# Recommender head on one core: rate indices packed into the constants, director tail folded into the mixed chunk

## The chip, the cores and the metric

One core of one Trainium2 chip. The metric is device time in microseconds of one launch, as the median of several runs. The kernel before takes 213.87 us (three runs, 213.67 to 214.27).

## What is computed

There are 2048 rows. Each has a rate index (0 to 5) and three multi-hot rows of 0/1 integers over 25 genres, 2186 directors and 8030 actors. The reference, cut to what matters:

```python
def _multihot_emb(idx_int, W):
    x = idx_int.astype(jnp.float32)
    emb = jnp.einsum('bv,ev->be', x, W)
    return emb / jnp.sum(x, axis=1, keepdims=True)
rate_emb = emb_rate[rate_idx]
genre_emb = _multihot_emb(genre_idx, W_genre)
director_emb = _multihot_emb(director_idx, W_director)
actors_emb = _multihot_emb(actors_idx, W_actor)
feats = jnp.concatenate((rate_emb, genre_emb, director_emb, actors_emb), axis=1)
return jnp.einsum('bf,ef->be', feats, W_lin) + b_lin
```

The embedding width is 64; everything arrives as 32-bit integers or floats.

## The kernel before

**Stream.** The vocabulary entries lie on partitions, in 80 chunks of 128 entries: 17 director chunks, one mixed chunk (94 odd actors on partitions 0 to 93, 25 genres from partition 96) and 62 actor chunks. A slab is 40 chunks for one tile of 128 batch rows, so there are 16 tiles of 2 slabs, 32 slabs in all. GpSimd issues each slab as a DMA that casts int32 to bf16 (`load`, L188) into a ring of eight slots. The first eight loads go out at once; load n from n = 8 on waits (`wait_free`, L196) until TensorE has used slab n-8 and VectorE has checked it. The next-to-last slab is loaded in two halves (L206), the last in five parts (L210). Ten directors are left over; their 10 rows of 2048 come by a separate GpSimd DMA, `tail_bf` (L191), issued between load 0 and load 1.

**Constants.** SyncE issues, in this order, the first part of the weights (L155), `small` (L156: three 128x128 blocks of the linear layer, mostly half zeros; the rate part; the rate table), the rest of the weights (L157) and the rates, copied to six partitions from one row of 2048 (L158). The output goes out on the same queue at the end (L165).

**Preparation.** TensorE multiplies the weights into the linear layer in eleven groups (L437); ScalarE (L222, L218) and VectorE (L278, L269) split each product into three bf16 terms of `w_parts`. VectorE then turns the rates into one-hot rows: five operations over 6x2048 elements (L286 to L295), each behind the one before.

**Main loop.** For each tile TensorE starts with the ten odd directors (L450), then runs the 80 chunks (L421, 193 moving columns: three terms and a column of ones that counts). The slab's 17 director chunks and the genres go to the bank `dirgen`, the rest to `acts`. After slab 0 it multiplies the one-hot rows by the rate table (L484) for all tiles. VectorE keeps the OR of all slabs in `seen` (L339), a test that all entries are 0 or 1; L300 does this for the tail. At the end that test must be complete (L357 to L385, ScalarE L235, TensorE L489) before the branch that would redo everything for other integers is passed over.

**Order.** Each engine's program is a hand-written list with semaphore waits; nothing is scheduled at run time. The waits that the change touches are: VectorE on `rate_landed` (L284), TensorE on `onehot_ready` (L481) and `small_landed` (L424).

Of the kernel before, what the change touches and what calls it, by code (L numbers as in the profile page):

```python
# [26 lines left out]
GENRE_AT = 96  # L27
# [6 lines left out]
assert CHUNKS % SLAB == 0 and ACT_TAIL <= GENRE_AT and GENRE_AT + GENRES <= P and SHARED < HALF  # L34
# [20 lines left out]
SMALL_COLS = BLOCKS * 2 * E + 2 * E + RATES  # L55
# [4 lines left out]
def rec_head(nc, x_stream, x_dirtail, rate, w_pairs, small, out):  # L60
    with ExitStack() as ctx:  # L61
# [17 lines left out]
        rate_wrap = rate_i[:, :].bitcast(F32)  # L79
        row_no_i = sb("row_no_i", [RATES, 1], I32)  # L80
        row_no = sb("row_no", [RATES, 1], F32)
        small_sb = sb("small_sb", [P, SMALL_COLS], F32)
        at = BLOCKS * 2 * E
        lin_block = small_sb[:, 0:at].rearrange("p (g n) -> p g n", g=BLOCKS)
# [20 lines left out]
        wide_tail_raw = ring_words[0:DIR_TAIL, 3, 0:P]  # L105
# [13 lines left out]

        landed = [sem(f"x_landed_{r}") for r in range(RING)]  # L120
# [3 lines left out]
        tail_landed, rate_landed, small_landed = sem("tail_landed"), sem("rate_landed"), sem("small_landed")  # L124
# [26 lines left out]
        @block.sync  # L151
        def _(sp):
            sp.sem_inc(wide_free, 1)
            w_flat = w32[:, :, :].rearrange("p s v -> p (s v)")
            sp.dma_start(w_flat[:, 0:first_cols], w_pairs[:, 0:first_cols]).then_inc(w_landed[0], 16)  # L155
            sp.dma_start(small_sb[:, :], small).then_inc(small_landed, 16)  # L156
            sp.dma_start(w_flat[:, first_cols:], w_pairs[:, first_cols:]).then_inc(w_landed[1], 16)  # L157
            sp.dma_start(rate_i[:, :], rate[:, :].broadcast_to([RATES, BATCH])).then_inc(rate_landed, 16)  # L158

            rows = out.rearrange("(p b) e -> p b e", b=NB)
            for i, (lo, hi) in enumerate(((0, NB - 1), (NB - 1, NB))):
                sp.wait_ge(dg_merged, 2 * hi)
                sp.wait_ge(act_merged, hi)
                sp.dma_start(rows[:, lo:hi], out_sb[:, lo:hi, :]).then_inc(out_done[i], 16)  # L165
            sp.wait_ge(verdict, 1)
            is_wide = sp.value_load(wide[0:1, 0:1], min_val=0, max_val=1)
            for i in range(2):
                sp.wait_ge(out_done[i], 16)
            with sp.If(is_wide == 1):  # L170
                with sp.Fori(0, NB) as q:
                    sp.wait_ge(wide_merged, past(3 * q))
                    sp.dma_start(wide_tail_raw, x_dirtail[:, bass.ds(q * P, P)]).then_inc(wide_tail_landed, 16)
                    with sp.Fori(0, SLABS) as s:
# [5 lines left out]
                    sp.wait_ge(wide_merged, past(3 * q + 3))  # L180
                    sp.dma_start(rows[:, bass.ds(q, 1)], out_sb[:, 0:1, :]).then_inc(wide_stored, 16)
                    sp.wait_ge(wide_stored, 16 * q + 16)
                    sp.sem_inc(wide_free, 1)

        @block.gpsimd
        def _(pool):
# [4 lines left out]
            nc.gpsimd.dma_start(tail_bf[:, :], x_dirtail[:, :]).then_inc(tail_landed, 16)  # L191
            nc.gpsimd.iota(row_no_i[:, :], [[0, 1]], base=0, channel_multiplier=1).then_inc(rate_step, 1)
# [60 lines left out]
        def _(dve):  # L253
            dve.sem_inc(wide_merged, 1)
            nc.vector.memset(seen[:, :], 0).then_inc(zeroed, 1)
            nc.vector.memset(minus_one[:, :], -float(ONE_BITS))
            nc.vector.memset(ones_f[:, :], 1.0)
            nc.vector.memset(onehot[:, :], 1.0)
            nc.vector.memset(w_parts[:, :, ONES:ONES + 1], 1.0).then_inc(constants, 1)
            dve.wait_ge(constants, 1)  # L260
            nc.vector.memset(w_parts[GENRE_AT:P, W_STREAM + SHARED, ONES:ONES + 1], 0.0)
            for start in range(0, GENRE_AT, 32):
                fixed = nc.vector.memset(w_parts[start:start + 32, W_GENRE, ONES:ONES + 1], 0.0)
            fixed.then_inc(constants, 1)
# [8 lines left out]
            nc.vector.tensor_copy(rate_table[0:RATES], acts[0][0:RATES, 0, 0:E]).then_inc(table_ready, 1)  # L273
# [142 lines left out]
        def _(pe):  # L416
# [26 lines left out]
            for q in range(NB):  # L443
# [6 lines left out]
                mm(dg_q, 0, tail_bf[:, q * P:(q + 1) * P], W_DIRTAIL, True, rows=DIR_TAIL)  # L450
# [42 lines left out]
            with pe.If(pe.value_load(wide[0:1, 0:1], min_val=0, max_val=1) == 1):  # L493
                def wide_chunk(region, t, weights, start=False, stage=wide_x, rows=P):
                    return nc.tensor.matmul(region[:, t, 0:E + 1], stage, weights[0:rows], start=start, stop=False, skip_group_check=True)
# [6 lines left out]
                with pe.Fori(0, NB) as q:  # L502
                    pe.wait_ge(wide_merged, past(3 * q))
                    pe.wait_ge(wide_tail_conv, q + 1)
                    wide_chunk(dg[0], 0, wide_fixed[:, 0, :], True, wide_tail, DIR_TAIL)
# [3 lines left out]
                    wide_wait(q, SHARED)  # L509
                    wide_chunk(dg[0], 1, wide_fixed[:, 1, :])  # L510
# [7 lines left out]
def _layout(a, np):  # L518
# [6 lines left out]
    x[full_d:full_d + ACT_TAIL] = a["r_actors_idx"][:, full_a:].T  # L525
    x[full_d + GENRE_AT:full_d + GENRE_AT + GENRES] = a["r_genre_idx"].T
# [5 lines left out]
    w[W_DIRTAIL, :, 0:DIR_TAIL] = a["L0_rec_W_director"][:, full_d:]  # L532
# [35 lines left out]
```

## Time and profile before

| | |
|---|---|
| median of 3 runs | 213.87 us (213.67 to 214.27) |
| the profiled execution | 214.03 us |
| its span in the profile | 212.2 us |
| mean granted TensorE clock | 0.885 of full speed |
| busy share of the span: PE / DVE / ACT / POOL | 72% / 69% / 8% / 10% |
| DMA moved | 45.72 MB written, mean 215 GB/s |
| HBM read | 86.97 MB, 412 GB/s over the span |

How to read it: an engine's busy share is an average over stages. The DMA share is the busy share of the core's 16 DMA engines; where two packets of an engine overlap it can pass 1. The span leaves out what lies around the program's own instructions; the time of a run holds it.

### The profile page before, as it was taken

Reading aid. Unit: us, or ns where it says so; the run is one execution under the profiler, and the core shown is the slowest. Engines: PE = TensorE matmul, PEld = TensorE weight load, DVE = VectorE, ACT = ScalarE, POOL = GpSimd, SP = SyncE. Lnnn points to the kernel's source line nnn. Section 1 sums busy time; section 2 is a strip of 40 time slices with the busy share of each in tenths; the row PEclk is TensorE's granted clock in tenths of the full one; section 3 lists DMA queues with packets and bytes.
Section 4 is the critical chain, followed back from the end, with each engine's and each line's share of the span. In section 5 each row is a group of like instructions: output and inputs, shape, how many; then the busy total and the mean of one; then the engine's idle time right before and its main releaser. Section 6 shows DMA issues by size and latency. Waiting matters only on the chain.

```text
span 212.2 us, 3333 instructions
## 1 busy us (share of the span) xinstructions
PE 152.6 (72%) x1436; PEld 141.3 (67%) x1436; DVE 146.3 (69%) x193; ACT 17.9 (8%) x32; POOL 20.5 (10%) x43
## 2 busy tenths in 40 slices
PE   0806955499999999688558556875855877845974
PEld 0706944499999999687547556865754767845862
DVE  6322899947999999985573738567473757637994
ACT  2202870000000000000000000000000000000043
POOL 7100000010101010001000000000014000000000
PEclk9975796556999999969979999698899797999999
DMA  7999999999999999999999999999999999999990
GB/s 204 308 308 223 214 216 215 216 216 216 217 216 217 216 217 214 217 212 218 214 215 216 216 217 216 216 216 216 217 216 216 217 214 216 216 215 206 210 228 18
DMA packets 6106, 45.72 MB, mean 215 GB/s; under 512 B 828, under 2 KB 1084, under 8 KB 2118
## 3 DMA queue, kind: packets, MB, share of 16 engines
q0 software_dynamic: 5360, 41.99, 94.5%
q1 hardware_dynamic: 732, 3.53, 4.4%
q8 instruction: 11, 0.18, 0.3%
q14 instruction: 3, 0.02, 0.0%
HBM read 86.97 MB, written 0.52 MB: 412 GB/s over the span
## 4 chain that ended last, share of the span: by engine, by line
DMA 57%; PE 4%; DVE 2%; POOL 1%; issue 1%; ACT 0%; ACTq 0%; DVEq 0%; POOLq 0%
DMA ring<-x_stream 57%; PE acts L421 4%; DVE seen L339 1%; POOL ring L210 1%; ACT junk L235 0%; DVE sums_dg L304 0%; DVE seen L382 0%; DVE out_sb L316 0%; DVE sums_act L304 0%; PE products L489 0%; DVE inv_dg L303 0%; DVE wide L385 0%; ACTq L61 0%; DVE out_sb L330 0%; DVE out_sb L319 0%
## 5 line engine op out<-in xcount | busy, mean ns | idle before, releaser
L421 PE MATMUL acts<-w_parts,ring 128*128 128x193 bf16 x1008 | 100.7, 262 | 19.9 <-DMA ring<-x_stream 19.7
L339 DVE TENSOR_TENSOR seen<-seen,ring 128x2560 uint32<-128x2560 uint32 x30 | 84.7, 2824 | 40.3 <-DMA ring<-x_stream 39.2
L421 PEld LDWEIGHTS acts<-w_parts,ring 128*128 128x128 bf16 x1008 | 93.4, 104 | 24.8 <-DMA ring<-x_stream 23.2
L421 PE MATMUL dirgen<-w_parts,ring 128*128 128x193 bf16 x288 | 29.9, 260 | 19.4 <-DMA ring<-x_stream 16.8
L421 PEld LDWEIGHTS dirgen<-w_parts,ring 128*128 128x128 bf16 x288 | 25.4, 102 | 22.0 <-DMA ring<-x_stream 18.3
L188 POOL DMA_DIRECT2D ring<-x_stream x30 | 16.0, 540 | 134.6 <-PE acts L421 71.2
L235 ACT ACTIVATE junk<-ring,minus_one 128x1536 bf16<-128x1536 uint16 (+1 forms) x2 | 2.3, 1148 | 156.1 <-DMA ring<-x_stream 156.1
L484 PE MATMUL rates<-small_sb,onehot 7*128 7x64 f32 x32 | 7.1, 418 | 4.2 <-DVE onehot L295 4.2
L484 PEld LDWEIGHTS rates<-small_sb,onehot 7*128 7x128 f32 x32 | 6.9, 326 | 4.6 <-DVE onehot L295 4.6
L437 PE MATMUL rates<-small_sb,w 128*128 128x128 f32 x18 | 4.4, 414 | 7.4 <-DMA w<-w_pairs 7.4
L437 PEld LDWEIGHTS rates<-small_sb,w 128*128 128x128 f32 x18 | 3.9, 315 | 7.7 <-DMA w<-w_pairs 7.7
L304 DVE TENSOR_REDUCE sums_dg<-dirgen 128x128 f32<-128x384 f32 x16 | 8.6, 538 | 0.0
L316 DVE SCALAR_TENSOR_TENSOR out_sb<-sums_dg,inv_dg,rate_terms 128x64 f32<-128x64 f32 x16 | 4.6, 284 | 5.3 <-ACT rate_terms L228 3.7
L278 DVE TENSOR_TENSOR w_rest<-rates,w_parts 128x512 f32<-128x512 f32 (+1 forms) x3 | 1.7, 558 | 8.7 <-ACT w_parts L222 8.6
L269 DVE TENSOR_TENSOR w_parts<-w_rest,w_parts 128x512 bf16<-128x512 f32 (+1 forms) x11 | 7.0, 646 | 0.0
L218 ACT CAST w_parts<-w_rest 128x512 bf16<-128x512 f32 (+1 forms) x11 | 6.5, 593 | 1.7 <-DVE w_rest L278 1.6
L437 PE MATMUL products<-small_sb,w 128*128 128x128 f32 x32 | 5.7, 353 | 0.0
L330 DVE SCALAR_TENSOR_TENSOR out_sb<-sums_act,inv_act,out_sb 128x64 f32<-128x64 f32 x16 | 4.5, 284 | 1.4
L437 PEld LDWEIGHTS products<-small_sb,w 128*128 128x128 f32 x32 | 5.4, 261 | 0.2 <-issue 0.2
L304 DVE TENSOR_REDUCE sums_act<-acts 128x64 f32<-128x192 f32 x16 | 5.4, 338 | 0.0
L319 DVE SCALAR_TENSOR_TENSOR out_sb<-sums_dg,inv_dg,out_sb 128x64 f32<-128x64 f32 x16 | 4.6, 285 | 0.6
L278 DVE TENSOR_TENSOR w_rest<-products,w_parts 128x512 f32<-128x512 f32 x4 | 2.8, 692 | 3.1 <-ACT w_parts L222 2.9
(54 smaller groups left out, 62.6 us busy)
## 6 DMA issues: line engine op xcount, KB each, us to landing
ring<-x_stream POOLq DMA_DIRECT2D x30, 1280.0 KB, 39.5
w<-w_pairs SPq DMA_DIRECT2D x1, 2048.0 KB, 15.8
ring<-x_stream POOLq DMA_DIRECT2D x2, 640.0 KB, 43.8
ring<-x_stream POOLq DMA_DIRECT2D x2, 384.0 KB, 42.1
w<-w_pairs SPq DMA_DIRECT2D x1, 576.0 KB, 4.1
out<-out_sb SPq DMA_DIRECT2D x1, 480.0 KB, 6.1
small_sb<-small SPq DMA_DIRECT2D x1, 259.0 KB, 4.3
ring<-x_stream POOLq DMA_DIRECT2D x1, 256.0 KB, 44.1
```

The source lines that it names most:

```text
L188: nc.gpsimd.dma_start(ring[:, n % RING, :], x_stream[n]).then_inc(landed[n % RING], 16)
L218: nc.scalar.copy(w_parts[:, lo:hi, E:2 * E], w_rest[:, i % 2, 0:hi - lo, :]).then_inc(mid_done, 1)
L269: nc.vector.tensor_tensor(w_parts[:, lo:hi, 2 * E:3 * E], w_rest[:, i % 2, 0:hi - lo, :], w_parts[:, lo:hi, E:2 * E], ALU.subtract).then_i ...
L278: nc.vector.tensor_tensor(w_rest[:, i % 2, 0:hi - lo, :], product_banks[i % 8][:, 0:hi - lo, :], w_parts[:, lo:hi, 0:E], ALU.subtract).the ...
L304: nc.vector.tensor_reduce(sums, region[:, tiles, 0:3 * E].rearrange("p t (k e) -> p t e k", k=3), AX_X, ALU.add).then_inc(summed, 1)
L316: nc.vector.scalar_tensor_tensor(out_sb[:, q, :], sums_dg[:, 0, :], inv_dg[:, 0, :], rate_terms[:, q, :], ALU.mult, ALU.add).then_inc(dg_m ...
L319: nc.vector.scalar_tensor_tensor(out_sb[:, q, :], sums_dg[:, 1, :], inv_dg[:, 1, :], out_sb[:, q, :], ALU.mult, ALU.add).then_inc(dg_merge ...
L330: nc.vector.scalar_tensor_tensor(out_sb[:, q, :], sums_act[:, 0, :], inv_act[:, :], out_sb[:, q, :], ALU.mult, ALU.add).then_inc(act_merge ...
L339: nc.vector.tensor_tensor(seen[:, :], seen[:, :], ring[:, n % RING, :].bitcast(U32), ALU.bitwise_or).then_inc(checked, 1)
L421: return nc.tensor.matmul(region[:, t, 0:MOVING], entries, w_parts[0:rows, slot, 0:MOVING], start=start, stop=False, skip_group_check=True)
L437: last = nc.tensor.matmul(product_banks[i % 8][:, at:at + 2, :].rearrange("p s e -> p (s e)"), w32[:, pair, :], lin_block[:, block_of, :], ...
L484: last = nc.tensor.matmul(rates_ps[:, t, :], onehot[:, t * P:(t + 1) * P], rate_table, start=True, stop=True)
```

## The change

The rates no longer have a transfer of their own: they ride in `small` as 16 integer columns (row p*16+q at partition p, column q). VectorE clamps them there (128x16 elements), compares them with each of the six rates into `hots`, and TensorE multiplies each tile's 128x7 slice by an identity matrix, which gives one-hot rows in four PSUM banks; ScalarE copies them to `onehot`. The identity comes from an iota on GpSimd and a comparison on VectorE.

The linear layer's blocks come without their zeros (three 128x64 instead of three 128x128); VectorE zeroes `lin_block` and ScalarE copies the halves into place. The columns of counts of three weight slots come in `small` as well.

Nine of the ten odd directors move into free partitions 94 to 102 of the mixed chunk, and the genres to 103 to 127. For each tile one more matmul over partitions 64 to 127 of the mixed chunk adds the nine directors to `dirgen`; the separate tail transfer keeps one row of 2048 instead of ten, cut into 16 pieces of 128.

VectorE's zeroing of `seen` moves behind the rates. The product with the rate table uses `spare[0]` instead of `acts[0]`, so group 0 waits for `table_ready`, and groups 4 on wait for `onehot` to leave its banks.

```diff
-SMALL_COLS = BLOCKS * 2 * E + 2 * E + RATES
+HOTS = RATES + 1
+SMALL_COLS = BLOCKS * E + 2 * E + RATES + NB + BLOCKS
...
-        tail_bf = sb("tail_bf", [DIR_TAIL, BATCH], BF16)
-        rate_i = sb("rate_i", [RATES, BATCH], I32)
-        onehot = sb("onehot", [RATES + 1, BATCH], F32)
+        tail_bf = sb("tail_bf", [1, BATCH], BF16)
+        hots = sb("hots", [P, NB, HOTS], F32)
+        onehot = sb("onehot", [HOTS, BATCH], F32)
...
-            sp.dma_start(small_sb[:, :], small).then_inc(small_landed, 16)
+            sp.dma_start(small_raw[:, :], small).then_inc(small_landed, 16)
             sp.dma_start(w_flat[:, first_cols:], w_pairs[:, first_cols:]).then_inc(w_landed[1], 16)
-            sp.dma_start(rate_i[:, :], rate[:, :].broadcast_to([RATES, BATCH])).then_inc(rate_landed, 16)
...
             load(0)
-            nc.gpsimd.dma_start(tail_bf[:, :], x_dirtail[:, :]).then_inc(tail_landed, 16)
-            nc.gpsimd.iota(row_no_i[:, :], [[0, 1]], base=0, channel_multiplier=1).then_inc(rate_step, 1)
+            nc.gpsimd.dma_start(tail_bf[:, :].rearrange("o (c n) -> o c n", n=P), x_dirtail.rearrange("o (c n) -> o c n", n=P)
+                                ).then_inc(tail_landed, 16)
+            nc.gpsimd.iota(steps[:, :], [[1, P]], base=0, channel_multiplier=-1).then_inc(rate_step, 1)
...
+            act.wait_ge(small_landed, 16)
+            act.wait_ge(blocks_zeroed, 1)
+            for half in range(2):
+                lo = half * E
+                nc.scalar.copy(lin_block[lo:lo + E, :, lo:lo + E],
+                               small_sb[lo:lo + E, 0:BLOCKS * E].rearrange("p (g n) -> p g n", g=BLOCKS)).then_inc(blocks_ready, 1)
+            act.wait_ge(hots_mm, 1)
+            for i in range(HOT_BANKS):
+                width = BATCH // HOT_BANKS
+                nc.scalar.copy(onehot[:, i * width:(i + 1) * width], hot_banks[i]).then_inc(onehot_ready, 1)
...
-            nc.vector.memset(seen[:, :], 0).then_inc(zeroed, 1)
+            nc.vector.memset(lin_block[:, :, :], 0.0).then_inc(blocks_zeroed, 1)
+            nc.vector.memset(hots[:, :, :], 1.0).then_inc(rate_step, 1)
...
-            nc.vector.memset(onehot[:, :], 1.0)
...
+            nc.vector.tensor_scalar(identity[:, :], steps[:, :], 0.0, None, ALU.is_equal).then_inc(identity_ready, 1)
+            dve.wait_ge(small_landed, 16)
+            nc.vector.tensor_copy(rate_f[:, :], rate_i).then_inc(rate_step, 1)
...
+            nc.vector.tensor_scalar(rate_wrap[:, :], rate_f[:, :], 0.0, float(RATES - 1), ALU.max, ALU.min).then_inc(rate_step, 1)
+            dve.wait_ge(rate_step, 6)
+            for r in range(RATES):
+                hot = nc.vector.tensor_scalar(hots[:, :, r], rate_wrap[:, :], float(r), None, ALU.is_equal)
+            hot.then_inc(hots_ready, 1)
...
+            for g, slot in enumerate((W_DIRTAIL, W_STREAM + SHARED, W_GENRE)):
+                counting = nc.vector.tensor_copy(w_parts[:, slot, ONES:ONES + 1], counted[:, g, :])
+            counting.then_inc(constants, 1)
+            nc.vector.memset(seen[:, :], 0).then_inc(zeroed, 1)
...
-            dve.wait_ge(rate_landed, 16)
-            dve.wait_ge(constants, 2)
-            nc.vector.tensor_copy(onehot[0:RATES, :], rate_i[:, :]).then_inc(rate_step, 1)
...
-            nc.vector.tensor_scalar(onehot[0:RATES, :], rate_wrap[:, :], row_no[:, 0:1], None, ALU.is_equal).then_inc(onehot_ready, 1)
...
-            seen_tail = seen[0:DIR_TAIL, 0:BATCH // 2]
+            seen_tail = seen[0:1, 0:BATCH // 2]
...
+            pe.wait_ge(identity_ready, 1)
+            pe.wait_ge(hots_ready, 1)
+            for q in range(NB):
+                at = q % HOT_BANKS
+                last = nc.tensor.matmul(hot_banks[q // HOT_BANKS][:, at * P:(at + 1) * P], hots[:, q, :], identity[:, :],
+                                        start=True, stop=True)
+            last.then_inc(hots_mm, 1)
+            pe.wait_ge(blocks_ready, 2)
             pe.wait_ge(w_landed[0], 16)
             for i, (lo, hi) in enumerate(GROUPS):
                 if i >= 8:
                     pe.wait_ge(rest_done, i - 7)
-                if i == 6:
+                if i == 0:
                     pe.wait_ge(table_ready, 1)
+                if i >= 4:
+                    pe.wait_ge(onehot_ready, min(i - 3, HOT_BANKS))
...
+                            mm(dg_q, 0, ring[UPPER:P, slot, j * P:(j + 1) * P], W_DIRTAIL, rows=slice(UPPER, P))
                             mm(dg_q, 1, entries, W_GENRE).then_inc(dg_mm, 1)
...
-                        pe.wait_ge(onehot_ready, 1)
-                        pe.wait_ge(table_ready, 1)
+                        pe.wait_ge(onehot_ready, HOT_BANKS)
```

## Rows read from the trace of the kernel before

**Rows 1.** The page's chain that ended last: shares of the span by engine.

```profile
DMA 57%; PE 4%; DVE 2%; POOL 1%; issue 1%; ACT 0%; ACTq 0%; DVEq 0%; POOLq 0%
```

**Rows 2.** Windows: stretch, its length, busy time per engine, PEclk, DMA share, GB/s.

```profile
2.00:12.00 10.00, 4.51 (x20) 4.01 (x20) 5.98 (x13) 1.72 (x4) 4.24 (x9) 1.00 1.01 308
12.00:20.00 8.00, 2.46 (x11) 2.46 (x12) 0.16 (x1) 0.78 (x2) 0.00 (x0) 0.59 1.05 266
60.00:200.00 140.00, 105.69 (x1080) 98.41 (x1079) 97.37 (x119) 0.00 (x0) 13.71 (x26) 0.93 1.02 215
...
207.00:208.00 1.00, 0.73 (x8) 0.50 (x6) 0.85 (x2) 0.00 (x0) 0.00 (x0) 1.00 0.26 56
208.00:209.00 1.00, 0.74 (x7) 0.52 (x8) 0.25 (x1) 0.81 (x2) 0.00 (x0) 1.00 0.03 4
```

**Rows 3.** The chain of waits in order of time: start us, us, what.

```profile
75.59 33.47 DMA ring<-x_stream
...
114.53 43.22 DMA ring<-x_stream
...
163.75 44.97 DMA ring<-x_stream
...
208.75 0.43 DVE seen L382
```

**Rows 4.** DMA queues: packets, MB, share of 16 engines' span.

```profile
q0 software_dynamic: 5360, 41.99, 94.5%
q1 hardware_dynamic: 732, 3.53, 4.4%
q8 instruction: 11, 0.18, 0.3%
```

**Rows 5.** DMA issues of the touched transfers: KB each, us to landing where shown.

```profile
small_sb<-small SPq DMA_DIRECT2D x1, 259.0 KB, 4.3
...
rate_i<-rate SPq DMA_DIRECT2D x1, 48.0 KB
tail_bf<-x_dirtail POOLq DMA_DIRECT2D x1, 40.0 KB, 15.8
```

**Rows 6.** Timeline of GpSimd: loads 8 and 9 of the stream.

```profile
44.70 0.54 POOL L188 DMA_DIRECT2D ring<-x_stream  x1 [38.38 <-DVE seen L339]
52.83 0.53 POOL L188 DMA_DIRECT2D ring<-x_stream  x1 [7.59 <-PE acts L421]
```

**Rows 7.** Timeline of VectorE: zeroing, the five one-hot steps' first and last, first checks.

```profile
1.45 2.19 DVE L255 MEMSET seen<- 128x2560 uint32 x1 [1.45 <-PEq L562]
...
32.70 1.21 DVE L286 CAST onehot<-rate_i 6x2048 f32<-6x2048 int32 x1
...
38.82 1.27 DVE L295 TENSOR_SCALAR onehot<-rate_i,row_no 6x2048 f32<-6x2048 f32 x1
40.02 1.21 DVE L300 TENSOR_TENSOR seen<-seen,tail_bf 10x1024 uint32<-10x1024 uint32 x1
...
41.33 2.83 DVE L339 TENSOR_TENSOR seen<-seen,ring 128x2560 uint32<-128x2560 uint32 x1
```

**Rows 8.** Timeline of TensorE and ScalarE in the preparation.

```profile
5.64 0.38 PE L425 MATMUL acts<-small_sb 64*6 64x64 f32 x2 [5.64 <-DMA small_sb<-small]
...
5.95 3.78 PE L437 MATMUL products<-small_sb,w 128*128 128x128 f32 x16
...
17.54 3.35 PE L437 MATMUL rates<-small_sb,w 128*128 128x128 f32 x14 [7.39 <-DMA w<-w_pairs]
19.22 0.58 ACT L222 CAST w_parts<-rates 128x512 bf16<-128x512 f32 x1 [8.36 <-PE rates L437]
```

**Rows 9.** Groups of instructions on GpSimd and TensorE: count | busy us, mean ns | idle before.

```profile
L192 POOL IOTA row_no_i<- 6x1 int32 x1 | 0.1, 118 | 0.1
...
L421 PE MATMUL dirgen<-w_parts,tail_bf 10*128 10x193 bf16 x16 | 4.0, 251 | 0.6 <-DVE w_rest L278 0.6
```

**Rows 10.** The page's busy time, share of the span and instructions of each engine.

```profile
PE 152.6 (72%) x1436; PEld 141.3 (67%) x1436; DVE 146.3 (69%) x193; ACT 17.9 (8%) x32; POOL 20.5 (10%) x43
```

More of the change, by code:

```diff
@@ L26 @@
 ACT_TAIL = ACTORS - ACT_CHUNKS * P
-GENRE_AT = 96
+MIXED_DIR = DIR_TAIL - 1
+DIR_AT = ACT_TAIL
+GENRE_AT = DIR_AT + MIXED_DIR
+UPPER = P // 2
 CHUNKS = DIR_CHUNKS + 1 + ACT_CHUNKS
@@ L33 @@
 SHARED = DIR_CHUNKS
-assert CHUNKS % SLAB == 0 and ACT_TAIL <= GENRE_AT and GENRE_AT + GENRES <= P and SHARED < HALF
+assert CHUNKS % SLAB == 0 and GENRE_AT + GENRES == P and DIR_AT >= UPPER and SHARED < HALF
 W_DIRTAIL, W_STREAM, W_GENRE = 0, 1, CHUNKS + 1
@@ L54, with rec_head @@
 DIR_DIR, ACT_ACT, ACT_GEN = 0, 1, 2
-SMALL_COLS = BLOCKS * 2 * E + 2 * E + RATES
+HOTS = RATES + 1
+SMALL_COLS = BLOCKS * E + 2 * E + RATES + NB + BLOCKS
 ONE_BITS = 0x3F80
 REGION = 256
-def rec_head(nc, x_stream, x_dirtail, rate, w_pairs, small, out):
+def rec_head(nc, x_stream, x_dirtail, w_pairs, small, out):
     with ExitStack() as ctx:
@@ L75, in rec_head @@
         w_rest = sb("w_rest", [P, 2, GROUP, E], F32)
-        tail_bf = sb("tail_bf", [DIR_TAIL, BATCH], BF16)
-        rate_i = sb("rate_i", [RATES, BATCH], I32)
-        onehot = sb("onehot", [RATES + 1, BATCH], F32)
[L79 to L84, printed above, removed]
+        tail_bf = sb("tail_bf", [1, BATCH], BF16)
+        rate_f, rate_wrap = sb("rate_f", [P, NB], F32), sb("rate_wrap", [P, NB], F32)
+        hots = sb("hots", [P, NB, HOTS], F32)
+        onehot = sb("onehot", [HOTS, BATCH], F32)
+        steps = sb("steps", [P, P], I32)
+        identity = sb("identity", [P, P], F32)
+        small_raw = sb("small_sb", [P, SMALL_COLS], I32)
+        small_sb = small_raw[:, :].bitcast(F32)
+        at = BLOCKS * E
+        lin_block = sb("lin_block", [P, BLOCKS, 2 * E], F32)
         lin_rate = small_sb[0:E, at:at + E]
@@ L87, in rec_head @@
         emb_t = small_sb[0:E, at + 2 * E:at + 2 * E + RATES]
+        at += 2 * E + RATES
+        rate_i = small_raw[:, at:at + NB]
+        counted = small_sb[:, at + NB:at + NB + BLOCKS].rearrange("p (g o) -> p g o", o=1)
         inv_dg, inv_act = sb("inv_dg", [P, 2, 1], F32), sb("inv_act", [P, 1], F32)
@@ L104, in rec_head @@
         wide_fixed = ring_words[:, 2, 0:2 * (E + 1)].bitcast(F32).rearrange("p (s e) -> p s e", e=E + 1)
-        wide_tail_raw = ring_words[0:DIR_TAIL, 3, 0:P]
+        wide_tail_raw = ring_words[0:1, 3, 0:P]
         wide_tail = wide_tail_raw.bitcast(F32)
@@ L118, in rec_head @@
                          slots(acts[1]), slots(dg[1]), slots(acts[0]), slots(dg[0])]
+        HOT_BANKS = 4
+        hot_banks = [b[0:HOTS, :, :].rearrange("p a e -> p (a e)") for b in product_banks[4:]]
         landed = [sem(f"x_landed_{r}") for r in range(RING)]
@@ L123, in rec_head @@
         w_landed = [sem(f"w_landed_{i}") for i in range(2)]
-        tail_landed, rate_landed, small_landed = sem("tail_landed"), sem("rate_landed"), sem("small_landed")
+        tail_landed, small_landed = sem("tail_landed"), sem("small_landed")
+        blocks_zeroed, blocks_ready = sem("lin_blocks_zeroed"), sem("lin_blocks_ready")
+        identity_ready, hots_ready, hots_mm = sem("identity_ready"), sem("hots_ready"), sem("hots_mm")
         product_mm = sem("product_mm")
@@ L254, in _ @@
             dve.sem_inc(wide_merged, 1)
-            nc.vector.memset(seen[:, :], 0).then_inc(zeroed, 1)
+            nc.vector.memset(lin_block[:, :, :], 0.0).then_inc(blocks_zeroed, 1)
+            nc.vector.memset(hots[:, :, :], 1.0).then_inc(rate_step, 1)
             nc.vector.memset(minus_one[:, :], -float(ONE_BITS))
             nc.vector.memset(ones_f[:, :], 1.0)
-            nc.vector.memset(onehot[:, :], 1.0)
             nc.vector.memset(w_parts[:, :, ONES:ONES + 1], 1.0).then_inc(constants, 1)
+            dve.wait_ge(rate_step, 2)
+            nc.vector.tensor_scalar(identity[:, :], steps[:, :], 0.0, None, ALU.is_equal).then_inc(identity_ready, 1)
+            dve.wait_ge(small_landed, 16)
+            nc.vector.tensor_copy(rate_f[:, :], rate_i).then_inc(rate_step, 1)
+            dve.wait_ge(rate_step, 3)
+            nc.vector.tensor_scalar(rate_wrap[:, :], rate_f[:, :], 0.0, float(RATES), ALU.is_lt, ALU.mult).then_inc(rate_step, 1)
+            dve.wait_ge(rate_step, 4)
+            nc.vector.tensor_tensor(rate_f[:, :], rate_f[:, :], rate_wrap[:, :], ALU.add).then_inc(rate_step, 1)
+            dve.wait_ge(rate_step, 5)
+            nc.vector.tensor_scalar(rate_wrap[:, :], rate_f[:, :], 0.0, float(RATES - 1), ALU.max, ALU.min).then_inc(rate_step, 1)
[3 more added lines that the diff above has]
+            hot.then_inc(hots_ready, 1)
             dve.wait_ge(constants, 1)
[L261 to L264, printed above, removed]
+            for g, slot in enumerate((W_DIRTAIL, W_STREAM + SHARED, W_GENRE)):
+                counting = nc.vector.tensor_copy(w_parts[:, slot, ONES:ONES + 1], counted[:, g, :])
+            counting.then_inc(constants, 1)
+            nc.vector.memset(seen[:, :], 0).then_inc(zeroed, 1)
             def group_lo(i):
@@ L417, in _, with mm @@
             pe.sem_inc(wide_used, 1)
-            def mm(region, t, entries, slot, start=False, rows=P):
-                return nc.tensor.matmul(region[:, t, 0:MOVING], entries, w_parts[0:rows, slot, 0:MOVING],
+            def mm(region, t, entries, slot, start=False, rows=slice(0, P)):
+                return nc.tensor.matmul(region[:, t, 0:MOVING], entries, w_parts[rows, slot, 0:MOVING],
                                         start=start, stop=False, skip_group_check=True)
             pe.wait_ge(small_landed, 16)
-            nc.tensor.matmul(acts[0][0:RATES, 0, 0:E], emb_t, lin_rate, start=True, stop=True).then_inc(table_mm, 1)
+            nc.tensor.matmul(spare[0][0:RATES, 0, 0:E], emb_t, lin_rate, start=True, stop=True).then_inc(table_mm, 1)
+            pe.wait_ge(identity_ready, 1)
[6 more added lines that the diff above has]
+            pe.wait_ge(blocks_ready, 2)
             pe.wait_ge(w_landed[0], 16)
@@ L449, in _ @@
                     pe.wait_ge(dg_merged, 2 * q - 2)
-                mm(dg_q, 0, tail_bf[:, q * P:(q + 1) * P], W_DIRTAIL, True, rows=DIR_TAIL)
+                mm(dg_q, 0, tail_bf[:, q * P:(q + 1) * P], W_DIRTAIL, True, rows=slice(0, 1))
                 for s in range(SLABS):
@@ L493, in _, with wide_chunk @@
             with pe.If(pe.value_load(wide[0:1, 0:1], min_val=0, max_val=1) == 1):
-                def wide_chunk(region, t, weights, start=False, stage=wide_x, rows=P):
-                    return nc.tensor.matmul(region[:, t, 0:E + 1], stage, weights[0:rows], start=start, stop=False, skip_group_check=True)
+                def wide_chunk(region, t, weights, start=False, stage=wide_x, rows=slice(0, P)):
+                    return nc.tensor.matmul(region[:, t, 0:E + 1], stage, weights[rows], start=start, stop=False, skip_group_check=True)
                 def wide_wait(q, c):
@@ L504, in _ @@
                     pe.wait_ge(wide_tail_conv, q + 1)
-                    wide_chunk(dg[0], 0, wide_fixed[:, 0, :], True, wide_tail, DIR_TAIL)
+                    wide_chunk(dg[0], 0, wide_fixed[:, 0, :], True, wide_tail, slice(0, 1))
                     with pe.Fori(0, SHARED) as c:
@@ L509, in _ @@
                     wide_wait(q, SHARED)
+                    wide_chunk(dg[0], 0, wide_fixed[:, 0, :], stage=wide_x[UPPER:P, :], rows=slice(UPPER, P))
                     wide_chunk(dg[0], 1, wide_fixed[:, 1, :])
@@ L525, in _layout @@
     x[full_d:full_d + ACT_TAIL] = a["r_actors_idx"][:, full_a:].T
+    x[full_d + DIR_AT:full_d + DIR_AT + MIXED_DIR] = a["r_director_idx"][:, full_d:full_d + MIXED_DIR].T
     x[full_d + GENRE_AT:full_d + GENRE_AT + GENRES] = a["r_genre_idx"].T
@@ L531, in _layout @@
     w[W_GENRE, :, GENRE_AT:GENRE_AT + GENRES] = a["L0_rec_W_genre"]
-    w[W_DIRTAIL, :, 0:DIR_TAIL] = a["L0_rec_W_director"][:, full_d:]
+    w[W_DIRTAIL, :, DIR_AT:DIR_AT + MIXED_DIR] = a["L0_rec_W_director"][:, full_d:full_d + MIXED_DIR]
+    w[W_DIRTAIL, :, 0] = a["L0_rec_W_director"][:, -1]
     w[W_STREAM:W_STREAM + DIR_CHUNKS] = a["L0_rec_W_director"][:, 0:full_d].reshape(E, DIR_CHUNKS, P).transpose(1, 0, 2)
@@ L540, in _layout @@
     for g, (upper, lower) in enumerate(((lin_director, lin_director), (lin_actor, lin_actor), (lin_actor, lin_genre))):
-        small[0:E, g * 2 * E:g * 2 * E + E] = upper
-        small[E:P, g * 2 * E + E:(g + 1) * 2 * E] = lower
-    rate_at = BLOCKS * 2 * E
+        small[0:E, g * E:(g + 1) * E] = upper
+        small[E:P, g * E:(g + 1) * E] = lower
+    rate_at = BLOCKS * E
     small[0:E, rate_at:rate_at + E] = w_lin_t[0]
     small[RATES, rate_at + E:rate_at + 2 * E] = a["L0_rec_b_lin"]
-    small[0:E, rate_at + 2 * E:] = a["L0_rec_emb_rate"].T
+    small[0:E, rate_at + 2 * E:rate_at + 2 * E + RATES] = a["L0_rec_emb_rate"].T
+    rate_at += 2 * E + RATES
+    small[:, rate_at:rate_at + NB] = a["r_rate_idx"].reshape(P, NB).view(w.dtype)
+    rate_at += NB
+    small[0, rate_at] = 1
+    small[DIR_AT:GENRE_AT, rate_at] = 1
+    small[0:ACT_TAIL, rate_at + 1] = 1
+    small[GENRE_AT:P, rate_at + 2] = 1
     return {
         "x_stream": stream,
-        "x_dirtail": np.ascontiguousarray(columns(a["r_director_idx"][:, full_d:].T)),
-        "rate": columns(a["r_rate_idx"].reshape(1, BATCH)),
+        "x_dirtail": np.ascontiguousarray(columns(a["r_director_idx"][:, -1:].T)),
         "w_pairs": np.ascontiguousarray(pairs).reshape(P, PAIRS * P),
-        "small": small,
+        "small": small.view(np.int32),
     }
```

10 lines of the change are left out of this document (1 added, 9 removed).

## The prediction

> **What bounds the kernel now.** I read the page's chain first: 57% of the span is the stream's DMA, and no engine has more than 4% [rows 1]. A chain through one long transfer can hide whose fault its length is, so I read the windows next: from 2 us on the 16 DMA engines are busy all the time, share 1.01, 1.05, 1.02, at 215 GB/s once only the stream is left [rows 2]. The chain in order of time says the same from inside: the loads issued at 75.59 and at 114.53 land at 109.06 and 157.75, eight slabs apart, so 6.09 us a slab [rows 3]. Thirty-two slabs are 195 us of a 212.2 us span. The last slab lands at 208.72, and 3.5 us follow: the final check and the store [rows 3]. So the time is the sum of what the DMA engines must carry before the last slab, plus a fixed end. What the other engines do counts only where it makes a load come too late.
>
> It does not. Load 8 goes out at 44.70, load 9 at 52.83 [rows 6]. The load at 75.59 is the eighth of the waiting ones, slab 15; counted back from its landing by 6.09 us a slab, slab 7 lands at 60.3 and slab 8 at 66.4. The queue would run dry only if load 8 came 15.6 us later or load 9 13.6 us later.
>
> A third view decides the size. Between 207 and 208 us the DMA share is 0.26, between 208 and 209 it is 0.03 [rows 2]: most engines have finished, and about four of 16, then one, carry on. A slab has landed only when all 16 have, so the end is set by the latest engine, not by the mean.
>
> **The change, by DMA bytes.** Prices: the queue of the constants moved 3.53 MB in 4.4% of 16 engines' span, 9.34 us, so 0.378 MB/us, 23.6 kB/us per engine; the casting queue 41.99 MB in 94.5%, 200.5 us, so 0.209 MB/us, 13.1 kB/us per engine [rows 4].
> - The blocks without zeros: `small` goes from 518 to 345 columns of 4 bytes on 128 partitions, 259 KB to 172.5 KB [rows 5]. 88.6 kB at 0.378 MB/us are 0.23 us on every engine, since its 128 rows divide evenly.
> - The rate transfer goes: 48 KB, six rows of 8,192 bytes [rows 5]. Spread evenly it is 0.13 us each; a row that stays on one engine costs that engine 0.35 us and the others nothing.
> - The tail goes from ten rows to one: 40 KB to 4 KB [rows 5]. Even, 0.20 us falls away; by rows, 0.31 us on ten engines. What stays is 4.1 kB, 0.02 us at the queue's price. Its sixteen pieces are small; no row prices such pieces, and the upper bound is that they cost as much as the old tail, 0.31 us, which takes that gain away. I take 0.02, since the price of the same queue is the nearest row.
>
> The sum is 0.54 us on the mean; by rows, 0.21 us for an engine that had neither a rate row nor a tail row, 0.53 with a tail row alone, 0.87 with both. Which engine ends last no view names. It ends late because it had more to do than others, so one with rows is likelier than one without; but once it is relieved, the next late engine takes over. I take 0.65, between the mean and the heaviest.
>
> [...]
>
> [...]
>
> **The change, by engines.** All of this is costed at nothing, and what hides it is the 13.6 us by which load 9 is early [rows 6].
> - Removed from VectorE: the one-hot chain, 7.3 us from 32.70 to 40.02, between the last weight group and the first check at 41.33 [rows 7]. L300 stays, on one partition.
> - Added to VectorE, early: ten operations over 16 columns, the identity, the block zeroing, the counts; none is longer than the 2.19 us zeroing of 2560 columns that moves behind them [rows 7]. They now wait for `small`, which TensorE has at 5.64 [rows 8]; behind that wait stand the zeroing and the rate table's copy, and group 0 on TensorE waits for that copy.
> - Added to TensorE: 16 float32 products over 128 columns, 32 records at 0.24 us (3.78 us for 16), 7.6 us at most, about 7 to 14.6 us; twice that at the lower clock. Today TensorE stands idle for 7.39 us there, until 17.54 [rows 8]. Groups 0 and 1, 18 records or 4.3 us, then end at 18.9: 1.4 us late. ScalarE adds four copies of some 0.58 us, 2.3 us, and the splits of groups 0 and 1, which now fall into the queue, twice 1.2 us [rows 8]. Together 6 us late at worst, 14 us at half clock, less 7.3 us: the first check comes between 1 us earlier and 6 us later. Either is inside the 13.6 us.
> - Added in the loop: one matmul a tile, 0.25 us like the tail's [rows 9]; the last belongs to slab 30, and TensorE waits for data after it. Without that cover it would cost 0.25 us once.
> - GpSimd's iota over 128 columns, instead of 0.12 us [rows 9] perhaps as long as an issue, 0.54 us [rows 6], stands before load 1. Load 0 alone keeps the engines busy for 6 us. SyncE issues one transfer less, with nothing behind it till the output.
>
> Against the profiled execution: 214.03 - 0.65 = 213.4. It lies 0.16 us above the median of the runs, so the forecast for the median is 213.87 - 0.65 = 213.2.
>
> **Rivals.**
> 1. The last engine carried neither row, or a lightly loaded one takes over at once: 0.21 us, 213.7. For it: the stream is 200 us long, and a few tenths early on need not decide which engine is last. Against it: the others are done 1 to 2 us earlier, so something early or late put extra work on that one.
> 2. The last engine had both rows and stays last: 0.87 us, 213.0. [...]
> 3. The change does not free what it says: the DMA share above 1 in the weight phase [rows 2] means packets of two queues overlap, and the removed ones ran beside the stream. Gain 0, 213.9. Against it: 1.05 leaves only a twentieth of the time to overlap.
> 4. Slower: instruction fetches. They are DMA packets too: 11 in 0.3% of 16 engines' span [rows 4], 0.93 us each, and each sits on one engine. TensorE gets some 96 more instructions (48 matmuls with their loads) on 2872 [rows 10], a third of one fetch. If that pushes one more fetch onto the engine that ends last, and that engine carried neither row, the result is +0.93 - 0.21 = +0.72, 214.6. It decides from the point where the extra fetch comes before 208 us. The starved queue, with load 9 over 13.6 us late, is the same sign and less likely.
>
> **How the numbers follow.** 0.55 for the forecast (213.2, its own range 212.9 to 213.5), 0.15 for rival 1, 0.15 for rival 2, 0.07 for rival 3, 0.08 for rival 4. About 0.3%, 0.64 us, is what a measurement here can tell from no change, so faster means under 213.23: a little more than half of the forecast, 0.31, and nearly all of rival 2, 0.14, make 0.45. Same, 213.23 to 214.51: 0.47. Slower: 0.08. The range is 212.7 to 214.1: down to rival 2 with 0.3 us for the end, up past rivals 1 and 3 to an extra fetch less the forecast's gain (213.87 + 0.93 - 0.65 = 214.15).
>
> **What would show it.** Right: both small transfers smaller or gone in the queues (3.53 MB to about 3.39, 41.99 to 41.95); 6.09 us a slab unchanged; the last landing 0.5 to 0.9 us earlier and 3.5 us behind it as before; the first check at 35 to 47 us with no change of the end; loads 8 and 9 before 60 and 66 us. The DMA share at the end would fall off sooner or more steeply. Wrong: a DMA share well under 1 in any stretch between 2 and 206 us, a slab pitch other than 6.09, a fetch more than 11, or a longer end after the last landing.

## The result and the profile after

213.41 us, median of 21 runs (213.17 to 213.73), against 213.87 before (213.57 to 214.27, 21 runs): ratio 0.9979, 95% interval 0.9972 to 0.9985. That is 0.45 us faster, 0.32 to 0.60. The forecast was 0.65 (213.2), which lies outside that interval; its range, 212.7 to 214.1, holds the time of before as well, so that 213.41 lies in it says little.

The profiled execution took 213.27 us, 0.14 under its median, where that of before was 0.16 over its own. So the two traces differ by 0.76 us, 0.3 more than the medians; where sizes are at stake the medians count.

The chain of waits after, in order of time (start us, us, what), for [rows 3]:

```profile
64.55 43.70 DMA ring<-x_stream
...
112.17 44.77 DMA ring<-x_stream
...
162.94 45.01 DMA ring<-x_stream
...
207.98 0.44 DVE seen L412
```

Slab 15, the eighth of the waiting loads, lands at 108.25 and slab 23 at 156.94, each 0.81 us earlier than before: 6.09 us a slab, as before. The last slab lands at 207.95 instead of 208.72, and 3.5 us follow up to the span's end at 211.5, as before. The stream runs at the same pace and its end lies earlier by what went at the start.

DMA queues after (packets, MB, share of 16 engines' span), for [rows 4]:

```profile
q0 software_dynamic: 5360, 41.95, 94.7%
q1 hardware_dynamic: 720, 3.39, 4.2%
q8 instruction: 11, 0.18, 0.3%
```

0.14 MB are gone from the queue of the constants and 0.04 MB from the casting queue; the instruction fetches are 11, no more than before.

Windows after (stretch, length, busy time per engine, PEclk, DMA share, GB/s), for [rows 2]:

```profile
12.00:20.00 8.00, 6.90 (x60) 6.38 (x58) 4.05 (x7) 6.22 (x13) 0.00 (x0) 1.00 1.04 267
...
60.00:200.00 140.00, 101.12 (x979) 88.98 (x978) 87.94 (x107) 0.00 (x0) 12.13 (x23) 0.91 1.02 215
...
204.00:205.00 1.00, 0.79 (x10) 0.80 (x11) 0.93 (x3) 0.02 (x1) 0.00 (x0) 1.00 1.12 325
205.00:206.00 1.00, 0.40 (x5) 0.17 (x2) 0.93 (x3) 0.78 (x2) 0.00 (x0) 1.00 0.68 222
206.00:207.00 1.00, 0.85 (x8) 0.63 (x8) 0.86 (x3) 0.04 (x1) 0.00 (x0) 1.00 0.40 92
207.00:208.00 1.00, 0.51 (x4) 0.29 (x5) 0.12 (x2) 0.70 (x2) 0.00 (x0) 1.00 0.11 17
208.00:209.00 1.00, 0.73 (x10) 0.47 (x10) 0.83 (x3) 0.67 (x3) 0.00 (x0) 1.00 0.00 0
```

The DMA share is above 1 until 205 us and then falls off over some 3 us. Between 207 and 208 us it is 0.11 where it was 0.26: still late engines, by an estimate from these shares of 16 engines two where there were four.

The preparation moved far more than the end did. Timeline of the engines after, for [rows 6 to 8]:

```profile
6.75 1.86 PE L460 MATMUL acts<-identity,hots 128*7 128x128 f32 x8 [1.19 <-DVE hots L300]
...
12.86 2.05 PE L477 MATMUL products<-lin_block,w 128*128 128x128 f32 x16
...
14.75 0.39 PE L477 MATMUL rates<-lin_block,w 128*128 128x128 f32 x2
...
16.23 1.83 PE L477 MATMUL rates<-lin_block,w 128*128 128x128 f32 x14 [1.10 <-DMA w<-w_pairs]
...
29.98 1.21 DVE L330 TENSOR_TENSOR seen<-seen,tail_bf 1x1024 uint32<-1x1024 uint32 x1
...
31.30 2.83 DVE L369 TENSOR_TENSOR seen<-seen,ring 128x2560 uint32<-128x2560 uint32 x1
...
34.67 0.54 POOL L201 DMA_DIRECT2D ring<-x_stream  x1 [28.24 <-DVE seen L369]
...
41.70 0.53 POOL L201 DMA_DIRECT2D ring<-x_stream  x1 [6.49 <-PE acts L451]
```

The first check starts at 31.30 instead of 41.33, load 8 goes out at 34.67 instead of 44.70, load 9 at 41.70 instead of 52.83. Ten microseconds earlier in the middle bring nothing at the end.

### The profile page after: what moved, and what is told of

It reads as the page before. It is cut to its first block, busy times and chain, and to the rows that moved or that the text cites. A ratio compares the mean times of both kernels' runs of the same rounds, so it can differ in the third digit from the quotient of the medians.

```text
span 211.5 us, 3443 instructions
## 1 busy us (share of the span) xinstructions
PE 157.2 (74%) x1484; PEld 137.6 (65%) x1484; DVE 139.5 (66%) x198; ACT 20.5 (10%) x38; POOL 20.6 (10%) x43
## 4 chain that ended last, share of the span: by engine, by line
DMA 63%; PE 3%; DVE 2%; POOL 1%; issue 1%; ACT 0%; ACTq 0%; DVEq 0%; POOLq 0%
DMA ring<-x_stream 63%; PE acts L451 3%; DVE seen L369 1%; POOL ring L224 1%; ACT junk L261 0%; DVE sums_dg L334 0%; DVE seen L412 0%; DVE out_sb L346 0%; DVE sums_act L334 0%; PE products L529 0%; DVE inv_dg L333 0%; DVE wide L415 0%; ACTq L66 0%; DVE out_sb L360 0%; DVE out_sb L349 0%
## 5 line engine op out<-in xcount | busy, mean ns | idle before, releaser
L451 PE MATMUL acts<-w_parts,ring 128*128 128x193 bf16 x1008 | 96.3, 254 | 15.5 <-DMA ring<-x_stream 15.5
L451 PEld LDWEIGHTS acts<-w_parts,ring 128*128 128x128 bf16 x1008 | 89.3, 101 | 20.2 <-DMA ring<-x_stream 19.4
L451 PE MATMUL dirgen<-w_parts,ring 128*128 128x193 bf16 (+1 forms) x304 | 40.5, 290 | 26.7 <-DMA ring<-x_stream 25.5
L451 PEld LDWEIGHTS dirgen<-w_parts,ring 128*128 128x128 bf16 (+1 forms) x304 | 30.8, 112 | 35.7 <-DMA ring<-x_stream 27.3
L451 PE MATMUL dirgen<-w_parts,tail_bf 1*128 1x193 bf16 x16 | 4.1, 256 | 2.1 <-DVE w_rest L321 2.1
L460 PE MATMUL acts<-identity,hots 128*7 128x128 f32 x16 | 3.8, 414 | 1.2 <-DVE hots L300 1.2
L451 PEld LDWEIGHTS dirgen<-w_parts,tail_bf 1*128 1x128 bf16 x16 | 1.5, 91 | 4.6 <-issue 4.6
L524 PE MATMUL rates<-small_sb,onehot 7*128 7x64 f32 x32 | 4.0, 281 | 0.0
L477 PE MATMUL products<-lin_block,w 128*128 128x128 f32 x32 | 4.0, 278 | 0.0
L524 PEld LDWEIGHTS rates<-small_sb,onehot 7*128 7x128 f32 x32 | 3.8, 194 | 0.2 <-issue 0.2
```

What stands on the lines that cost most here:

```text
L460: last = nc.tensor.matmul(hot_banks[q // HOT_BANKS][:, at * P:(at + 1) * P], hots[:, q, :], identity[:, :], start=True, stop=True)
L477: last = nc.tensor.matmul(product_banks[i % 8][:, at:at + 2, :].rearrange("p s e -> p (s e)"), w32[:, pair, :], lin_block[:, block_of, :], ...
L524: last = nc.tensor.matmul(rates_ps[:, t, :], onehot[:, t * P:(t + 1) * P], rate_table, start=True, stop=True)
```

## The experiments

All edits are made to the changed kernel. Times are compared with the kernel before, run beside them (its medians there: 213.64 for the first four kernels, 213.96 for the second four, 213.77 for the last two). "Later" is the difference of a kernel's ratio and 0.9979, times 213.87; with both intervals it is good to about 0.25 us, but only to 0.3 to 0.4 for the first four kernels and to 0.65 for the last. Two theories stand against each other: the end follows the engine that has most to carry, or the work evens out over the 16 engines and bytes at the queue's mean price count.

**Many rows on few engines.**

```diff
+            for i in range(24):
+                if i:
+                    sp.wait_ge(rate_landed, 16 * i)
+                sp.dma_start(rate_rows[:, :], rate[:, :].broadcast_to([RATES, BATCH])).then_inc(rate_landed, 16)
```

> Changed kernel, plus 24 copies of the old rate transfer (48 KB each, one row to six partitions), one after the other on SyncE's queue during the stream: 1.18 MB. If a row stays on one engine and the end follows the engine with most to carry, six engines get 24 x 8,192 bytes at 23.6 kB/us = 8.3 us each, and the end comes 6 to 8.3 us later: 219 to 222 us. If the work evens out over the 16 engines, it is 1.18 MB at 0.378 MB/us = 3.1 us: 216.5 us. If transfers beside the stream are hidden: 213.4 us.

220.36 us (219.77 to 220.60, 5 runs), ratio 1.0304 (1.0286 to 1.0322): 6.95 us later.

**The same bytes on all engines.**

```diff
+            for i in range(3):
+                if i:
+                    sp.wait_ge(rate_landed, 16 * i)
+                sp.dma_start(rate_rows[:, :], rate[:, :]).then_inc(rate_landed, 16)
```

Here `rate_rows` has 128 partitions of 768 words.

> Changed kernel, plus the same 1.18 MB as in the kernel with 24 rate transfers, but over all 128 partitions (three transfers of 128 x 3,072 bytes). All engines get the same, so both the theory of the last engine and that of the mean expect 1.18 MB at 0.378 MB/us = 3.1 us more: 216.5 us. Hidden transfers: 213.4 us.

216.20 us (216.13 to 216.34, 4 runs), ratio 1.0116 (1.0099 to 1.0133): 2.93 us later, against 3.1 expected. The same 1.18 MB cost 2.4 times as much in six rows as over 128. First the windows of the kernel with the six rows, then those of the one with 128:

```profile
204.00:205.00 1.00, 1.00 (x14) 1.00 (x13) 0.97 (x2) 0.00 (x0) 0.00 (x0) 1.00 0.94 172
205.00:206.00 1.00, 1.00 (x13) 0.75 (x11) 1.00 (x1) 0.00 (x0) 0.00 (x0) 1.00 0.57 113
206.00:207.00 1.00, 1.00 (x13) 0.84 (x11) 0.97 (x2) 0.00 (x0) 0.00 (x0) 1.00 0.39 77
207.00:208.00 1.00, 0.84 (x9) 0.52 (x9) 0.91 (x4) 0.00 (x0) 0.00 (x0) 1.00 0.42 82
208.00:209.00 1.00, 1.00 (x14) 1.00 (x12) 0.90 (x4) 0.00 (x0) 0.00 (x0) 1.00 0.40 79
```

```profile
206.00:207.00 1.00, 1.00 (x14) 1.00 (x13) 1.00 (x1) 1.00 (x2) 0.00 (x0) 1.00 1.14 206
207.00:208.00 1.00, 1.00 (x15) 1.00 (x13) 0.97 (x2) 0.02 (x1) 0.00 (x0) 1.00 1.12 342
208.00:209.00 1.00, 0.55 (x7) 0.32 (x4) 0.90 (x3) 0.00 (x0) 0.00 (x0) 1.00 0.68 215
```

The share is the thing to read. Six of 16 engines are 0.375; with the six rows the share falls to 0.39 to 0.42 and stays there for three microseconds, until the store of the first 15 tiles is issued at 208.35; from 209 to 210 us it is 0.92. With 128 rows it goes from 1.12 to 0.68 within a microsecond. The last of the 24 transfers was issued at 142.7 us. That the cost is 6.95 and not 8.3 us fits engines that were not the last to begin with, whose first 1.4 us or so of extra work, by the difference of the two, are free.

**More instruction fetches.**

```diff
+                if q:
+                    for i in range(34):
+                        nc.tensor.matmul(spare[1][0:1, 0, 0:1], w_parts[:, 0, 0:1], w_parts[:, 0, 0:1], start=True, stop=True)
```

> Changed kernel, plus 34 matmuls of one column before each tile but the first on TensorE (510, with their weight loads 1,020 instructions), into a bank that nobody reads. 180 KB in 11 fetches over about 2,970 TensorE instructions means some 4 more fetches. Theory of the last engine: each is 0.93 us on one engine, 0 to 0.93 us later if the four fall on different engines (213.4 to 214.3), up to 1.9 us if two fall on the one that ends last. Theory of the mean: 4 x 0.93 / 16 = 0.23 us, 213.6. The 34 matmuls a tile cost TensorE 2 to 3 us of the 4 to 5 us that it idles per tile, so they should not set the end.

213.21 us (213.15 to 214.26, 12 runs), ratio 0.9981 (0.9969 to 0.9993): no change. DMA queues and windows of this kernel:

```profile
q8 instruction: 15, 0.25, 0.4%
```

```profile
206.00:207.00 1.00, 0.85 (x8) 0.62 (x8) 0.86 (x3) 0.26 (x2) 0.00 (x0) 1.00 0.51 116
207.00:208.00 1.00, 0.51 (x4) 0.28 (x4) 0.32 (x2) 0.70 (x2) 0.00 (x0) 1.00 0.19 31
208.00:209.00 1.00, 0.73 (x10) 0.47 (x10) 0.84 (x3) 0.66 (x3) 0.00 (x0) 1.00 0.00 0
```

Four more fetches came, as reckoned, and the share between 207 and 208 us rose from 0.11 to 0.19. That fits some engines that end later, but not the last one, for the last part of the stream lands at 207.97 us where it landed at 207.95.

**The output store behind the stream.**

```diff
-                sp.dma_start(rows[:, lo:hi], out_sb[:, lo:hi, :]).then_inc(out_done[i], 16)
...
+            pool.wait_ge(dg_merged, 2 * NB - 2)
+            pool.wait_ge(act_merged, NB - 1)
+            nc.gpsimd.dma_start(out.rearrange("(p b) e -> p b e", b=NB)[:, 0:NB - 1], out_sb[:, 0:NB - 1, :]).then_inc(out_done[0], 16)
```

The last tile's store stays on SyncE.

> Changed kernel, with the 480 KB output store of the first 15 tiles issued by GpSimd, on the queue of the stream and so behind its last parts, instead of by SyncE, where it runs between them. Theory of the last engine: every engine carries 30 KB less (30.7 kB at 23.6 kB/us = 1.3 us) before the last part lands, and the store then runs in the 3.5 us after it, in which the DMA engines are idle: 1.0 to 1.3 us faster, 212.1 to 212.4. If the store only fills gaps of early engines today, no change: 213.4. Slower (214 to 215) if the store at the end takes longer than the final check.

212.46 us (212.32 to 213.51, 12 runs), ratio 0.9955 (0.9941 to 0.9970): 0.51 us faster than the changed kernel and the fastest of all, but half of what was expected. Eight of the runs lie between 212.32 and 212.50, four between 213.22 and 213.51; the trace is of one of the eight. Its chain of waits, in order of time:

```profile
201.93 1.50 DVE seen L389
203.45 0.70 DVE seen L396
...
206.54 0.44 DVE seen L411
...
207.07 0.44 DVE seen L414
207.53 0.72 ACT junk L263
```

There is no DMA left in this chain from 200 us on. TensorE's weight loads for the last part, which wait for its landing, first in the changed kernel and then in this one:

```profile
208.00 0.28 PEld L451 LDWEIGHTS acts<-w_parts,ring 128*128 128x128 bf16 x4 [0.40 <-DMA ring<-x_stream]
```

```profile
206.60 0.29 PEld L453 LDWEIGHTS acts<-w_parts,ring 128*128 128x128 bf16 x4 [0.36 <-DMA ring<-x_stream]
```

So the last part landed 1.4 us earlier, about the 1.3 us that the 30 KB less on every engine were reckoned at. That is early enough for VectorE to become the limit: its checks run back to back from 201.93 to 207.5, and the rest of what the store had to give went into that.

**The three transfers put back, one at a time and together.**

```diff
-SMALL_COLS = BLOCKS * E + 2 * E + RATES + NB + BLOCKS
+SMALL_COLS = BLOCKS * E + 2 * E + RATES + NB + BLOCKS + 173
```

> Changed kernel with the constants padded to the old 518 columns (173 columns of zeros that nobody reads). Both theories: 88.6 kB more at 0.378 MB/us, 0.23 us later than the changed kernel, 213.64 us; 0.46 less 0.23 = 0.23 us faster than the kernel before.

213.69 us (213.30 to 213.90, 11 runs), ratio 0.9987 (0.9978 to 0.9996): 0.17 us later, where 0.23 was reckoned.

```diff
+            sp.dma_start(rate_rows[:, :], rate[:, :].broadcast_to([RATES, BATCH])).then_inc(rate_landed, 16)
```

> Changed kernel with the old rate transfer put back as it was (48 KB to six partitions, nobody reads it). Theory of the last engine: 0 or 0.35 us later (213.4 or 213.76), by whether the engine that ends last is one of its six. Theory of the mean: 0.13 us later, 213.54.

213.51 us (213.16 to 213.98, 12 runs), ratio 0.9985 (0.9975 to 0.9994): 0.13 us later. A window and a timeline of its preparation, which bear on the last point of the next section:

```profile
12.00:20.00 8.00, 4.66 (x30) 4.47 (x29) 2.36 (x4) 4.38 (x9) 0.00 (x0) 0.77 1.03 264
```

```profile
17.32 3.36 PE L481 MATMUL rates<-lin_block,w 128*128 128x128 f32 x14 [3.34 <-DMA w<-w_pairs]
...
33.71 2.83 DVE L373 TENSOR_TENSOR seen<-seen,ring 128x2560 uint32<-128x2560 uint32 x1
```

```diff
-        tail_bf = sb("tail_bf", [1, BATCH], BF16)
+        tail_bf = sb("tail_bf", [DIR_TAIL, BATCH], BF16)
...
+            nc.gpsimd.dma_start(tail_bf[:, :], x_dirtail[:, :]).then_inc(tail_landed, 16)
```

> Changed kernel with the old tail transfer put back (ten rows, of which one is used; 40 KB instead of 4 KB). Theory of the last engine: 0 or 0.29 us later (213.4 or 213.7). Theory of the mean: 0.18 us later, 213.59.

213.87 us (213.67 to 214.09, 11 runs), ratio 0.9995 (0.9986 to 1.0004): 0.34 us later.

> Changed kernel with all three old transfers put back: padded constants, rate rows, ten tail rows. All instructions of the engines are those of the changed kernel. If the gain is only DMA bytes, the time is that of the kernel before, 213.87 (213.7 to 214.0). If the rearranged work of the engines has a part of its own, it stays near 213.4 to 213.6.

213.93 us (213.63 to 214.34, 11 runs), ratio 1.0003 (0.9994 to 1.0012): 0.51 us later, the whole gain gone. Its windows at the end are those of [rows 2] again:

```profile
207.00:208.00 1.00, 0.85 (x8) 0.63 (x8) 0.86 (x3) 0.00 (x0) 0.00 (x0) 1.00 0.25 51
208.00:209.00 1.00, 0.60 (x5) 0.37 (x6) 0.17 (x2) 0.75 (x2) 0.00 (x0) 1.00 0.05 7
```

The engines do everything in the changed way in this kernel, and it takes the time of before. Its last part lands at 208.87 us (208.72 before, 207.95 after). So the gain is the DMA work, and a share of the engines' work in it is not seen within 0.25 us. Singly the three sum to 0.64 us against 0.51 together; at 0.25 us of uncertainty each, the single ones are not to be told from each other, and whether the rate rows cost 0.13 or 0.35 stays open.

**The cover of the preparation.**

```diff
+            for i in range(3):
+                if i:
+                    dve.wait_ge(pad_step, i)
+                nc.vector.memset(pad[:, :], 0).then_inc(pad_step, 1)
```

> Changed kernel, plus three zeroings of 128x2560 words (2.19 us each, 6.6 us) on VectorE between the last weight group and the first check, where the old one-hot chain of 7.3 us stood. Load 8 moves from 34.67 to about 41 us, slab 7 lands at 59.5. Theory that DMA alone sets the end: no change, 213.4. If the earlier release of the ring is a part of the gain: up to 213.9.

213.38 us (213.21 to 213.63, 11 runs), ratio 0.9981 (0.9972 to 0.9990): no change, though load 8 goes out at 43.27 us, close to the 44.70 of before [rows 6]. Then sixteen instead of three:

> The same with sixteen zeroings, 35 us. Load 8 moves to about 69.7 us, 10 us after slab 7 has landed at 59.5, and the cover of 24 us is used up. Theory of the cover: the DMA engines stand idle for the difference and the time of a transfer's start, 10 to 15 us: 224 to 229 us, with a gap in the DMA share at 60 to 73 us. If the ring were not the limit: 213.4.

236.62 us (236.03 to 238.18, 6 runs), ratio 1.1069 (1.1040 to 1.1098): 23 us later, beyond the 10 to 15 expected. Timeline and windows of this kernel:

```profile
30.82 2.19 DVE L331 MEMSET pad<- 128x2560 uint32 x1 [0.48 <-issue]
33.61 2.19 DVE L331 MEMSET pad<- 128x2560 uint32 x1 [0.60 <-DVE pad L331]
...
76.06 2.83 DVE L375 TENSOR_TENSOR seen<-seen,ring 128x2560 uint32<-128x2560 uint32 x1
...
79.43 0.53 POOL L203 DMA_DIRECT2D ring<-x_stream  x1 [73.00 <-DVE seen L375]
```

```profile
50.00:60.00 10.00, 0.00 (x0) 0.00 (x0) 7.84 (x4) 0.00 (x0) 0.00 (x0) 0.65 0.82 172
60.00:65.00 5.00, 0.00 (x0) 0.00 (x0) 3.80 (x3) 0.00 (x0) 0.00 (x0) 0.50 0.00 0
...
80.00:85.00 5.00, 3.74 (x20) 2.69 (x20) 4.89 (x3) 0.00 (x0) 0.53 (x1) 0.62 0.86 160
```

The expectation left out the 0.60 us between two zeroings: each takes 2.79 us, all together 44.7. Load 8 is 44.8 us late, at 79.43 instead of 34.67. The share of 0.82 between 50 and 60 us says that the data in flight ended at about 58; from 60 us until load 8 is out the share is 0. So the DMA engines stand idle for some 22 us, and the end moves by 23.3. By this run the cover is 44.8 - 23.3 = about 21.5 us in the changed kernel; counting slabs back from a landing gives 24.8 (59.5 less 34.67), as it lets slab 7 land later and load 8 start at once. Once the cover is used up, nearly the whole of the delay reaches the end.

## Why the prediction was right, and where not

- **The bound.** Right, and shown: 6.09 us a slab and 3.5 us behind the last landing in both traces; ten microseconds won in the preparation, and 8.6 us of delay added to load 8 there (three zeroings), move nothing; a delay has to pass some 21 us to count.
- **The gain is DMA work.** Right: with the three transfers back the gain is gone (1.0003).
- **Which engine.** The reading of the falling DMA share, that the latest engine sets the end, is shown by the six rows (6.95 us where the mean would give 3.1). The step from there to this change failed: "It ends late because it had more to do than others, so one with rows is likelier than one without." After the change no rows of any weight are left, and the engines still end some 3 us apart (shares of 0.68, 0.40 and 0.11), while the rows that went were worth at most 0.66 us to one engine, by the estimates of 0.35 and 0.31. What makes engines late stays open.
- **The size.** The step that was mis-sized is "I take 0.65, between the mean and the heaviest". Measured is 0.45 (0.32 to 0.60): the mean's 0.54 lies inside the interval, 0.65 does not. That relieving engines only helps until the next late one is last fits the share of 0.11 in the windows after; no run shows it singly. The padding of `small` alone, the same on all engines, measured 0.17 for 0.23, inside its uncertainty.
- **Rivals.** A gain of 0.21 (rival 1), of 0.87 (rival 2) and of 0 (rival 3) lie outside the interval. That an engine had both kinds of rows, as rival 2 takes it, no run shows: no view names the engines. Rival 4 had its count right (four fetches for 1,020 instructions) and its price did not show, which fits fetches on engines that were not last; its 214.6 stood outside the prediction's own range.
- **The preparation.** Costed at nothing, rightly, but the time given for the first check, 35 to 47 us, was missed: it came at 31.30. The step that failed is "Together 6 us late at worst, 14 us at half clock, less 7.3 us": it set the added work of TensorE and ScalarE against the chain that went, but that work delayed nothing. Groups 0 and 1 ended at 15.1 us, not at 18.9, and TensorE still waited for the second part of the weights until 16.23. So the 7.3 us of the chain came off whole. The other 2.7 us came from there on: TensorE had that part of the weights 1.3 us earlier than the 17.54 of before, and 14 product records took 1.83 us where they took 3.35 [rows 8]. The granted clock goes with these times: between 17 and 20 us it was 0.50 of full speed before, and 1.00 after; in the kernel with the rate transfer put back it is 0.50 there too, and its 14 records take 3.36 us. What sets the clock no run shows. Before, TensorE stood idle for 7.39 us until 17.54 [rows 8], with 0.59 on average between 12 and 20 us [rows 2]; after, it has work from 6.75 us with no gap over 1.1 us before 20 us, with 1.00; but the kernel with the rate transfer put back has the same work in the former gap, waits 3.34 us for the weights, and is granted 0.77 between 12 and 20 us. Its first check still comes at 33.71, so most of the ten microseconds do not hang on the clock.

## What to carry to other kernels

Where the DMA engines are busy from start to end (share 1.02 between 60 and 200 us here), count bytes at each queue's own price and leave the engines' work out, after checking how late a load may come. Transfers of few rows can cost over twice what their bytes cost on the mean (here 1.18 MB in six rows cost 2.4 times what they cost over 128); but taking some away can gain no more than the mean (0.45 us here, where the mean was 0.54). A store that is issued between the last loads can go behind them, into the time in which the DMA engines stand idle beside the final computation (share 0.00 between 208 and 209 us in the changed kernel; 1.4 us gained at the landing here, 0.51 us at the end), until the next engine is the limit.

## What was not expected of the hardware

- VectorE's OR of the tail took 1.21 us on ten partitions [rows 7] and 1.21 us on one, over 1024 columns each: the number of partitions made no difference there. The one-hot chain of 7.3 us over 2048 columns on six partitions became, over 16 columns on 128, steps like this one (timeline of after):

```profile
5.41 0.17 DVE L293 TENSOR_SCALAR rate_wrap<-rate_f 128x16 f32<-128x16 f32 x1
6.03 0.57 DVE L300 TENSOR_SCALAR hots<-rate_wrap 128x16 f32<-128x16 f32 x6
```

- Between two of the sixteen zeroings of 2.19 us, each waiting only for the one before, VectorE stood idle for 0.60 us. The first of them waits for nothing that the trace shows and has 0.48 us before it, so the semaphore need not be the cause.
